# A routed layer on one core: the expert's bias moves from TensorE to VectorE, and a row copy moves between scatters

## The chip, the cores and the metric

The kernel runs on one core of a Trainium2 chip. The metric is device time of one launch: the median of the runs, in microseconds (us). Of the kernel before, three runs took 2006.72, 2007.0 and 2008.46 us.

## The reference

A Mamba block with layer norms around it comes first, then a layer in which every sequence position is sent to one of eight experts. The route depends on the position alone, so the four sequences of a batch share it. Cut to the second part, which is all that the change touches:

```
x = x + layernorm(mamba(layernorm(x)))          # [4, 2048, 256]
idx = argmax(scores(position, tile_sigs))       # one expert of 8 per position
y = einsum('bsd,tod->bsto', layernorm(x), W) + b
out = take(y, idx)                              # the expert's own row
result = x + layernorm(out)
```

## The kernel before

The Mamba part works through sixteen chunks of 512 tokens and takes most of the launch. The output of its last layer goes to a table in device memory, `x1_rows`, with one row per position that holds all four sequences (1024 numbers).

The routed part works on tiles of 128 positions, sorted by expert and filled up with empty row numbers where an expert has no multiple of 128. There are `NTILE` = 23 tiles; each has one expert and 128 x 4 tokens. Six of them are written out, twelve run in a hardware loop of two rounds of six, five are written out again (`tiles`). What each engine does for tile k, in its own order:

- GpSimd (POOL) issues the DMAs with row numbers. It gathers tile k+4 (L647), waits until tile k is finished (`o_done`), issues four scatters of it, one per sequence (L656), and copies the row numbers of tile k+5 into a small buffer (`set_row`, L642). That copy waits for the scatters of tile k-1, since it reuses their buffer; the gather after it waits for the copy (`row_set`).
- VectorE (DVE) finishes the output norm's factors of tile k-1 (L1389, L1391), takes the input norm's moments of tile k+2 as soon as that is gathered (L1375, L1382, L1384), takes the output moments of tile k's first two sequences out of PSUM (L1402), finishes the input norm's factors of tile k+2, adds the residual to tile k-1 (`add_x1`, L1413, 128x1024), and then takes tile k's other two sequences and their aggregates (L1402, L1382, L1384).
- ScalarE (ACT) takes the square roots (L825, L843), normalizes the output from PSUM into `go` (L849), copies transposes out of PSUM (L838) and normalizes the gathered input (L831).
- TensorE (PE) multiplies in two pairs of sequences (`po`, one PSUM bank each). Each pair begins with a product of a row of ones and the expert's bias, which fills the bank (L1094); four products with the expert's weights accumulate on it (L1098). Between the pairs it transposes tile k+1 (L1082). The expert's number is read into a register at each tile's start (L1089, `tile_exp`).

Semaphores order the engines; every engine runs its own list in order. `go` has three buffers. A buffer is written again when the scatters of the tile three back have landed; before, ScalarE waits for that in `o_apply`. The banks of `po` are free for tile k when ScalarE has normalized tile k-2 (`o_normed`).

The expert weights and biases are loaded by SyncE (SP) during the last chunk (L485, L486); the bias goes to one partition as 8 KB.

Of the kernel before, what the change touches and what calls it, by code (L numbers as in the profile page):

```python
# [139 lines left out]
def sandwich(nc, x, params_in, in_w, xp_w, dt_w, out_w, ln_w, ln_b, code, sigs, route_in, rows_in, norow_in,  # L140
# [9 lines left out]
    with ExitStack() as ctx:  # L150
# [105 lines left out]
        w_ffn = xc2[:, :, :, :].rearrange("p a b c -> p (a b c)").rearrange("p (e h o) -> p e h o", e=NE, h=NM)  # L256
        b_ffn = flat(xr)[0:1, 0:NE * DM].rearrange("p (e o) -> p e o", e=NE)
        ones_row = flat(xf)[0:1, 0:P]
        rows_of = [scratch[:, BATCH * DM * i:BATCH * DM * (i + 1)] for i in range(HB * ND * T // (BATCH * DM))]
# [68 lines left out]
        wf_loaded = sem("wf_loaded")  # L328
        ones_set = sem("ones_set")
        row_set = sem("row_set")  # L330
# [13 lines left out]
        g_evac = sem("g_evac")  # L344
        g_mult = sem("g_mult")
        o_stats = sem("o_stats")
        o_aggr = sem("o_aggr")
# [66 lines left out]
        def _(sp):  # L414
# [48 lines left out]
            for c in range(NCH):  # L463
                if c == 2:
                    sp.wait_ge(table_set, 16 * PJ)
                    sp.dma_start(tile_row[:], slots.rearrange("(k p) a -> p (k a)", p=P),
                                 allow_slow_non_contiguous=True).then_inc(table_read, 16)
                for g in range(G):
                    if g == 2 and c >= 3:
                        store_x1(c - 3)  # L470
                        load_xb(c - 2)
                    if g == 6 and c + 1 < NCH:
                        store_c(c + 1)
                    if g == 9 and c + 3 < NCH:
                        load_x(c + 3)
                    if G * c + g + 3 < G * NCH:
                        load_c(G * c + g + 3)
                    if g == 4 and c == NCH - 1:

                        sp.wait_ge(filled["T"], NM * NCH)  # L480
                        sp.dma_start(xf[:], x_ch[END]).then_inc(xf_loaded, 16)
                    if g == 8 and c == NCH - 1:

                        sp.wait_ge(skip_done, NT * NCH)
                        sp.dma_start(w_ffn, ffn_w).then_inc(wf_loaded, 16)  # L485
                        sp.dma_start(b_ffn, ffn_b).then_inc(wf_loaded, 16)  # L486
            store_x1(NCH - 3)
# [7 lines left out]
        def _(pool):  # L495
# [155 lines left out]

            def scatter(k, i):
                pool.wait_ge(o_done, k + 1)
                pool.sem_inc(scatter_due, 1)
                for b in range(BATCH):
                    nc.gpsimd.indirect_dma_start(  # L656
                        out=out_rows, out_offset=bass.IndirectOffsetOnAxis(ap=row[i][:], axis=0),
                        in_=go[i % 3][:, DM * b:DM * (b + 1)], in_offset=None, element_offset=b * SEQ * DM,
                        bounds_check=last_row, oob_is_err=False).then_inc(scattered[i], 16)
# [10 lines left out]
            def tile(k, turn_of, i, before, after):  # L670
                if after >= GATHER_AHEAD:
                    gather(k + GATHER_AHEAD, (i + GATHER_AHEAD) % GB)
                scatter(k, i)
                if after > GATHER_AHEAD:
                    ahead = i + GATHER_AHEAD + 1
                    set_row(k + GATHER_AHEAD + 1, turn_of + ahead // GB, ahead % GB)

            tiles(pool, tile)

        @block.scalar  # L680
        def _(act):
# [162 lines left out]

            def o_apply(k, turn_of, i):
                act.wait_ge(o_shifted, k + 1)
                wait(act, scattered[(i - 3) % GB], 16 * BATCH * (turn_of + (i >= 3)))
                for b in range(BATCH):
                    nc.scalar.activation(go[i % 3][:, DM * b:DM * (b + 1)],  # L849
                                         po[i % 2][b // 2][:, DM * (b % 2):DM * (b % 2 + 1)], ACT.Identity,  # L850
                                         bias=o_shift[:, b:b + 1], scale=o_rs[:, b:b + 1]).then_inc(o_normed, 1)
# [9 lines left out]
            def tile(k, turn_of, i, before, after):  # L861
                if before > 0:
                    o_root(k - 1)
                    o_apply(k - 1, turn_of - (i == 0), (i - 1) % GB)
                if after > 1:
                    g_root(k + 2)
                if after > 0:
                    g_evacuate(k + 1, i + 1)
                if after > 1:
                    g_apply(k + 2, (i + 2) % GB)  # L870

            tiles(act, tile)
            o_root(NTILE - 1)
            o_apply(NTILE - 1, (NTILE - 1) // GB, (NTILE - 1) % GB)

        @block.tensor
        def _(pe):
# [195 lines left out]

            pe.wait_ge(wf_loaded, 32)
            pe.wait_ge(ones_set, 1)

# [11 lines left out]
            def tile(k, turn_of, i, before, after):  # L1088
                e = pe.value_load(tile_exp[0:1, bass.ds(k, 1)], min_val=0, max_val=NE - 1)  # L1089
                pe.wait_ge(g_evac, NM * (k + 1))  # L1090
                wait(pe, o_normed, BATCH * (k - 1))
                for pair in range(2):
                    both = po[i % 2][pair][:, :].rearrange("p (b o) -> p b o", b=2)
                    nc.tensor.matmul(both, ones_row, b_ffn[:, bass.ds(e, 1), :].broadcast_to([1, 2, DM]), start=True,  # L1094
                                     stop=False)
                    for b in (2 * pair, 2 * pair + 1):
                        for h in range(NM):
                            last = nc.tensor.matmul(both[:, b % 2, :], gT[i % 2][:, h, P * b:P * (b + 1)],  # L1098
                                                    w_ffn[:, bass.ds(e, 1), h, :], start=False,
                                                    stop=(b % 2 == 1 and h == NM - 1))  # L1100
                    last.then_inc(g_mult, 1)
# [6 lines left out]
        def _(dve):  # L1108
# [258 lines left out]

            dve.wait_ge(end_x1, NT)
            nc.vector.memset(ones_row, 1.0).then_inc(ones_set, 1)

# [25 lines left out]
            def g_invert(k):  # L1396
                invert(k, g_mv, g_rs, g_std, g_shift, g_rooted, g_normed, g_rstd, g_shifted)

            def o_stat(k, i, b):
                wait(dve, o_aggr, BATCH * k)  # L1400
                dve.wait_ge(g_mult, 2 * k + b // 2 + 1)
                nc.vector.bn_stats(o_stat_sb[:, b, :],  # L1402
                                   po[i % 2][b // 2][:, DM * (b % 2):DM * (b % 2 + 1)]).then_inc(o_stats, 1)

# [14 lines left out]

            def tile(k, turn_of, i, before, after):  # L1420
                if before > 0:
                    o_invert(k - 1)
                if after > 1:
                    g_stat(k + 2, turn_of + (i + 2) // GB, (i + 2) % GB)
                    g_aggregate(k + 2)
                o_stat(k, i, 0)
                o_stat(k, i, 1)
                if after > 1:
                    g_invert(k + 2)
                if before > 0:  # L1430
                    add_x1(k - 1, (i - 1) % GB)
                o_stat(k, i, 2)
                o_stat(k, i, 3)
# [68 lines left out]
```

## Time and profile before

| | |
|---|---|
| median of three runs | 2007.0 us |
| the profiled execution | 2004.51 us |
| its span, first to last instruction | 2002.7 us |
| busy: PE, DVE, ACT, POOL | 1892.9, 1751.0, 1761.5, 1678.4 us |
| routed part | from 1796 us to the end |

The busy shares of the whole span (95% for PE) come from the Mamba part above all; what the routed part is bound by has to be read from a timeline and a chain of waits of its own stretch. In a timeline, a row gives start and length, and in brackets the idle time of that engine just before and what ended it.

### The profile page before, as it was taken

How to read it: one execution, taken by the hardware profiler on the slowest of the kernel's cores; microseconds unless marked ns; L12 is line 12 of the kernel's file. 1: busy time of each engine (PE TensorE's matmuls, PEld its weight loads, DVE VectorE, ACT ScalarE, POOL GpSimd, SP SyncE). 2: the span in 40 equal slices, each digit the busy share in tenths (PEclk: the TensorE clock that was granted, in tenths of full speed). 3: DMA queues.
4: the chain of work that ended last, by engine and by line, in shares of the span. 5: the costliest groups of instructions: out<-in, count | busy, mean ns of one | idle time of the engine just before them, and what ended most of it. 6: DMA issues, size and time to landing. Idle time of an engine off the chain costs nothing. (4 is left out here: it accounts for less than half of the span.)

```text
span 2002.7 us, 33722 instructions
## 1 busy us (share of the span) xinstructions
PE 1892.9 (95%) x11880; PEld 1443.3 (72%) x11881; DVE 1751.0 (87%) x2521; ACT 1761.5 (88%) x2880; POOL 1678.4 (84%) x945
## 2 busy tenths in 40 slices
PE   7889999999999999999999999999999998958996
PEld 4567778787777777777778787777777777745654
DVE  5888999999989999999999999989899998866675
ACT  2998999999999999999999999999999998846665
POOL 0598797989898998989898989898998989773766
PEclk9999999999999999999999999999999999988999
DMA  2111111121112111021212111211121110322231
GB/s 75 58 49 43 49 39 42 48 68 45 65 48 67 47 59 57 30 86 33 80 38 75 38 65 43 70 48 65 48 65 37 40 62 32 127 69 68 96 103 50
DMA packets 75844, 116.52 MB, mean 58 GB/s; under 512 B 12901, under 2 KB 38001, under 8 KB 75393
## 3 DMA queue, kind: packets, MB, share of 16 engines
q1 hardware_dynamic: 67442, 97.61, 15.6%
q0 software_dynamic: 8240, 16.81, 2.6%
q8 instruction: 94, 1.54, 0.3%
q14 instruction: 68, 0.56, 0.1%
HBM read 100.72 MB, written 20.99 MB: 61 GB/s over the span
## 5 line engine op out<-in xcount | busy, mean ns | idle before, releaser
L573 POOL TENSOR_TENSOR hb<-hb,cc 128x2048 f32<-128x2048 f32 x255 | 1161.1, 4556 | 57.6 <-DVE hb L1184 37.0
L1184 DVE TENSOR_TENSOR_SCAN hb<-dA,state,bx 128x512 f32<-128x512 f32 x768 | 946.8, 1265 | 68.4 <-PE bx L958 66.5
L734 ACT ACTIVATE dA<-dt,neg_a 128x512 f32<-128x512 f32 x1024 | 732.3, 715 | 40.7 <-DVE hb L1184 37.7
L746 ACT ACTIVATE v<-uT,bT 128x512 f32<-128x512 f32 x1020 | 726.5, 712 | 0.0
L958 PEld LDWEIGHTS bx<-params,v 128*128 128x128 f32 x4096 | 479.7, 141 | 291.3 <-issue 152.9
L958 PE MATMUL bx<-params,v 128*128 128x128 f32 x4096 | 622.1, 276 | 37.5 <-ACT v L746 20.2
L974 PE MATMUL y<-params,hb 128*128 128x128 f32 x4080 | 591.6, 274 | 7.7 <-POOL hb L573 7.6
L974 PEld LDWEIGHTS y<-params,hb 128*128 128x128 f32 x4080 | 475.6, 142 | 10.4 <-POOL hb L573 9.7
L1184 DVE TENSOR_TENSOR_SCAN hb<-dA,bx 128x512 f32<-128x512 f32 x256 | 301.2, 1207 | 39.0 <-PE bx L958 38.3
L907 PE MATMUL turn<-xr,conv_diag 128*128 128x512 f32 x384 | 187.0, 598 | 3.7 <-DVE xc L1139 3.7
L656 POOL DMA_INDIRECT out<-dt,row x92 | 92.4, 1005 | 59.9 <-DVE dt L1413 34.7
L902 PE MATMUL turn<-xnT,w_in 128*128 128x512 f32 x256 | 128.6, 612 | 0.9 <-DVE xnT L1151 0.9
L926 PE MATMUL turn<-xnT,w_in 128*128 128x512 f32 x256 | 128.5, 594 | 0.0
L938 PE MATMUL turn<-w_out,yg 128*128 128x256 f32 x480 | 123.5, 380 | 0.0
L566 POOL COPY state<-hb 128x4 f32<-128x4 f32 x192 | 36.5, 190 | 101.7 <-DVE hb L1184 100.5
L907 PEld LDWEIGHTS turn<-xr,conv_diag 128*128 128x128 f32 x384 | 63.9, 192 | 39.2 <-issue 33.9
L938 PEld LDWEIGHTS turn<-w_out,yg 128*128 128x128 f32 x480 | 81.8, 190 | 6.1
L691 ACT ACTIVATE xc<-turn,cb_half 128x512 f32<-128x512 f32 x64 | 43.7, 682 | 38.8 <-DVE turn L1134 37.8
L537 POOL TENSOR_TENSOR spt<-dt,xc 128x512 f32<-128x512 f32 x60 | 75.6, 1284 | 0.0
L531 POOL TENSOR_TENSOR dt<-dt,spt 128x512 f32<-128x512 f32 x60 | 74.7, 1282 | 0.0
L965 PE MATMUL y<-skip_diag,xc 128*128 128x128 f32 x512 | 68.0, 276 | 0.0
L965 PEld LDWEIGHTS y<-skip_diag,xc 128*128 128x128 f32 x512 | 62.2, 192 | 0.5 <-DVE yg L1173 0.3
(171 smaller groups left out, 2118.5 us busy)
## 6 DMA issues: line engine op xcount, KB each, us to landing
cc<-c_scratch SPq DMA_DIRECT2D x256, 256.0 KB, 3.2
xf<-in_x SPq DMA_DIRECT2D x17, 512.0 KB, 3.6
xb<-in_x SPq DMA_DIRECT2D x15, 512.0 KB, 4.8
x_rows<-ob SPq DMA_DIRECT2D x15, 512.0 KB, 3.2
xc<-in_ffn_w SPq DMA_DIRECT2D x1, 2048.0 KB
out<-dt,row POOLq DMA_INDIRECT x92, 2.4
w_in<-in_in_w SPq DMA_DIRECT2D x1, 1024.0 KB, 6.9
w_out<-in_out_w SPq DMA_DIRECT2D x1, 512.0 KB, 5.6
```

Source lines behind the costliest of these rows:

```text
L573: nc.gpsimd.tensor_tensor(hb[:, g % HB], hb[:, g % HB], cc[:, j % NCC:j % NCC + 1, :].broadcast_to([P, ND, T]), ALU.mult).then_inc(hc_done, 1)
L656: nc.gpsimd.indirect_dma_start(out=out_rows, out_offset=bass.IndirectOffsetOnAxis(ap=row[i][:], axis=0), in_=go[i % 3][:, DM * b:DM * (b + ...
L734: nc.scalar.activation(dA[:, unit % NDA, :], dt[c % 2][:, d, :], ACT.Exp, scale=neg_a[:, d, g:g + 1]).then_inc(da_done, 1)
L746: nc.scalar.activation(v[j % NV][:, m, :], uT[:, m, :], ACT.Copy, scale=bT[k % 2][:, m, s:s + 1]).then_inc(v_done, 1)
L902: last = nc.tensor.matmul(dst[:], w_in[:, i, P * d:P * (d + 1)], xnT[k % NX][:, i, :], start=(i == 0), stop=end)
L907: last = nc.tensor.matmul(dst[:], conv_diag[:, d, i, :], xr[:, d, i + 1:i + 1 + T], start=(i == 0), stop=end)
L926: last = nc.tensor.matmul(dst[:], w_in[:, i, col:col + P], xnT[k % NX][:, i, :], start=(i == 0), stop=end)
L938: nc.tensor.matmul(o, yg[:, b, P * m:P * (m + 1)], w_out[:, b, :], start=(b == 0), stop=False)
L958: last = nc.tensor.transpose(bx[unit % 2][:, P * m:P * (m + 1)], v[j % NV][:, m, P * d:P * (d + 1)], eye[:])
L965: last = nc.tensor.matmul(y[m][:, P * d:P * (d + 1)], xc[c % 2][:, d, P * m:P * (m + 1)], skip_diag[:, d, :], start=(d == 0), stop=False)
L974: last = nc.tensor.matmul(y[m][:, P * d:P * (d + 1)], hb[:, g % HB, d, P * m:P * (m + 1)], eye[:], start=False, stop=(n == UNITS - 1), is_ ...
L1184: nc.vector.tensor_tensor_scan(hb[:, g % HB, n % ND, :], dA[:, unit % NDA, :], bx[unit % 2][:], state[:, n:n + 1] if c % PER else 0.0, ALU ...
```

## The change

The bias no longer goes through TensorE. It is loaded to all 128 partitions (a broadcast DMA of 128 x 2048 numbers, 1 MB in SBUF). VectorE adds it while it takes the product out of PSUM: two operations of 128x512 per tile (`o_bias`), which write `go`. The output moments and ScalarE's normalization then read `go` in SBUF, and ScalarE normalizes in place. The waits move with it: the wait for the scatters of tile k-3 goes from ScalarE to VectorE, and TensorE's wait for a free bank is now for the bias addition of tile k-2. VectorE has to know the expert, so it reads the number into a register too.

Apart from that, GpSimd copies the row numbers between the second and the third scatter of a tile, no longer after the fourth.

```diff
-        b_ffn = flat(xr)[0:1, 0:NE * DM].rearrange("p (e o) -> p e o", e=NE)
-        ones_row = flat(xf)[0:1, 0:P]
+        b_ffn = flat(xr)[:, 0:NE * DM].rearrange("p (e o) -> p e o", e=NE)
...
-                        sp.dma_start(b_ffn, ffn_b).then_inc(wf_loaded, 16)
+                        sp.dma_start(b_ffn, ffn_b.broadcast_to([P, NE, DM])).then_inc(bf_loaded, 16)
...
             def tile(k, turn_of, i, before, after):
                 if after >= GATHER_AHEAD:
                     gather(k + GATHER_AHEAD, (i + GATHER_AHEAD) % GB)
-                scatter(k, i)
+                pool.wait_ge(o_done, k + 1)
+                pool.sem_inc(scatter_due, 1)
+                scatter(k, i, range(0, 2))
                 if after > GATHER_AHEAD:
                     ahead = i + GATHER_AHEAD + 1
                     set_row(k + GATHER_AHEAD + 1, turn_of + ahead // GB, ahead % GB)
+                scatter(k, i, range(2, BATCH))
...
-            def o_apply(k, turn_of, i):
+            def o_apply(k, i):
                 act.wait_ge(o_shifted, k + 1)
-                wait(act, scattered[(i - 3) % GB], 16 * BATCH * (turn_of + (i >= 3)))
                 for b in range(BATCH):
-                    nc.scalar.activation(go[i % 3][:, DM * b:DM * (b + 1)],
-                                         po[i % 2][b // 2][:, DM * (b % 2):DM * (b % 2 + 1)], ACT.Identity,
+                    nc.scalar.activation(go[i % 3][:, DM * b:DM * (b + 1)], go[i % 3][:, DM * b:DM * (b + 1)], ACT.Identity,
                                          bias=o_shift[:, b:b + 1], scale=o_rs[:, b:b + 1]).then_inc(o_normed, 1)
...
-                wait(pe, o_normed, BATCH * (k - 1))
+                wait(pe, biased, 2 * (k - 1))
                 for pair in range(2):
                     both = po[i % 2][pair][:, :].rearrange("p (b o) -> p b o", b=2)
-                    nc.tensor.matmul(both, ones_row, b_ffn[:, bass.ds(e, 1), :].broadcast_to([1, 2, DM]), start=True,
-                                     stop=False)
...
+            def o_bias(k, turn_of, i, pair, e):
+
+                dve.wait_ge(g_mult, 2 * k + pair + 1)
+                wait(dve, scattered[(i - 3) % GB], 16 * BATCH * (turn_of + (i >= 3)))
+                nc.vector.tensor_tensor(by_batch(go[i % 3])[:, 2 * pair:2 * pair + 2, :],
+                                        po[i % 2][pair][:, :].rearrange("p (b o) -> p b o", b=2),
+                                        b_ffn[:, bass.ds(e, 1), :].broadcast_to([P, 2, DM]), ALU.add).then_inc(biased, 1)
+
             def o_stat(k, i, b):
                 wait(dve, o_aggr, BATCH * k)
-                dve.wait_ge(g_mult, 2 * k + b // 2 + 1)
-                nc.vector.bn_stats(o_stat_sb[:, b, :],
-                                   po[i % 2][b // 2][:, DM * (b % 2):DM * (b % 2 + 1)]).then_inc(o_stats, 1)
+                dve.wait_ge(biased, 2 * k + b // 2 + 1)
+                nc.vector.bn_stats(o_stat_sb[:, b, :], go[i % 3][:, DM * b:DM * (b + 1)]).then_inc(o_stats, 1)
...
             def tile(k, turn_of, i, before, after):
+                e = dve.value_load(tile_exp[0:1, bass.ds(k, 1)], min_val=0, max_val=NE - 1)
                 if before > 0:
                     o_invert(k - 1)
...
+                o_bias(k, turn_of, i, 0, e)
                 o_stat(k, i, 0)
                 o_stat(k, i, 1)
...
+                o_bias(k, turn_of, i, 1, e)
                 o_stat(k, i, 2)
                 o_stat(k, i, 3)
```

How VectorE's list changes in the middle of a tile, from the aggregates of the gathered input to the residual. `turn0` is the PSUM bank of the first pair, `dt0` and `dt1` hold `go`, `xr` the biases; first before, then after:

```order
L1382 BN_AGGR mv<-stats 128x2 [waits g_stats,g_shifted]
L1382 BN_AGGR mv<-stats 128x2 x3
L1384 TENSOR_SCALAR mv<-mv 128x4 [waits g_aggr]
L1402 BN_STATS stats<-turn0 128x6 [waits g_mult,o_aggr] x2
L1389 RECIPROCAL rstd<-state 128x4 [waits g_normed,g_rooted]
L1391 SCALAR_TENSOR_TENSOR state<-mv,rstd 128x4 [waits g_rstd]
L1413 TENSOR_TENSOR dt0<-dt0,hb 128x1024 [waits o_normed]
L1402 BN_STATS stats<-turn1 128x6 [waits g_mult,o_aggr] x2
```

The same place of VectorE's list after the change:

```order
L1377 BN_AGGR mv<-stats 128x2 [waits g_stats,g_shifted]
L1377 BN_AGGR mv<-stats 128x2 x3
L1379 TENSOR_SCALAR mv<-mv 128x4 [waits g_aggr]
L1398 ISA [waits scattered2,g_mult]
L1398 TENSOR_TENSOR dt1<-turn0,xr 128x512
L1405 BN_STATS stats<-dt1 128x6 [waits biased,o_aggr] x2
L1384 RECIPROCAL rstd<-state 128x4 [waits g_normed,g_rooted]
L1386 SCALAR_TENSOR_TENSOR state<-mv,rstd 128x4 [waits g_rstd]
L1415 TENSOR_TENSOR dt0<-dt0,hb 128x1024 [waits o_normed]
L1398 TENSOR_TENSOR dt1<-turn1,xr 128x512 [waits scattered2,g_mult]
L1405 BN_STATS stats<-dt1 128x6 [waits biased,o_aggr] x2
```

One bias addition stands ahead of each pair's moments, and one of the two stands ahead of the residual. The moments now wait for VectorE's own addition.

At the end of a tile, VectorE's list before goes from the output aggregates straight to the next tile's factors:

```order
L1382 BN_AGGR mv<-stats 128x2 [waits o_stats,o_shifted]
L1382 BN_AGGR mv<-stats 128x2 x3
L1384 TENSOR_SCALAR mv<-mv 128x4 [waits o_aggr]
L1389 RECIPROCAL rstd<-state 128x4 [waits o_normed,o_rooted]
L1391 SCALAR_TENSOR_TENSOR state<-mv,rstd 128x4 [waits o_rstd]
```

After, the register load of the expert's number and its bounds check stand there:

```order
L1377 BN_AGGR mv<-stats 128x2 [waits o_stats,o_shifted]
L1377 BN_AGGR mv<-stats 128x2 x3
L1379 TENSOR_SCALAR mv<-mv 128x4 [waits o_aggr]
L1423 TENSOR_LOAD tile_exp
L1423 ISA x2
L1384 RECIPROCAL rstd<-state 128x4 [waits o_normed,o_rooted]
L1386 SCALAR_TENSOR_TENSOR state<-mv,rstd 128x4 [waits o_rstd]
```

The load is queued between the last operation of one tile and the operation that waits for ScalarE's square root.

GpSimd's list in two successive tiles before (`row3` is the row-number buffer of one tile, `dt0` its output):

```order
L656 DMA out<-dt0,row3 8192x256 [waits o_done]
L656 DMA out<-dt0,row3 8192x256 x3
L642 COPY row2<-tile_row 128x1 [waits scattered2]
L647 DMA hb<-x1_rows,row2 128x1024 [waits row_set]
L656 DMA out<-dt0,row4 8192x256 [waits o_done]
L656 DMA out<-dt0,row4 8192x256 x3
```

and after:

```order
L654 DMA out<-dt0,row3 8192x256 [waits o_done]
L654 DMA out<-dt0,row3 8192x256
L642 COPY row2<-tile_row 128x1 [waits scattered2]
L654 DMA out<-dt0,row3 8192x256 x2
L647 DMA hb<-x1_rows,row2 128x1024 [waits row_set]
L654 DMA out<-dt0,row4 8192x256 [waits o_done]
L654 DMA out<-dt0,row4 8192x256
```

Two scatters now stand between the copy and the gather that reads the copied numbers.

## Rows read from the trace of the kernel before

**Rows 1.** Busy time by stretch: length, PE, PEld, DVE, ACT, POOL, clock, DMA

```profile
1826.00:1976.00 150.00, 140.26 (x537) 90.22 (x537) 108.02 (x439) 101.19 (x230) 105.28 (x112) 0.94 0.28 91
```

**Rows 2.** Timeline of POOL: start, length, line, operation, idle before and its cause

```profile
1897.12 1.22 POOL L647 DMA_INDIRECT hb<-x_rows,row  x1 [0.82 <-POOL row L642]
...
1898.64 1.01 POOL L656 DMA_INDIRECT out<-dt,row  x1 [0.30 <-issue]
...
1904.55 1.06 POOL L647 DMA_INDIRECT hb<-x_rows,row  x1 [0.82 <-POOL row L642]
1906.87 1.01 POOL L656 DMA_INDIRECT out<-dt,row  x1 [1.26 <-DVE dt L1413]
...
1912.77 1.50 POOL L647 DMA_INDIRECT hb<-x_rows,row  x1 [0.82 <-POOL row L642]
```

**Rows 3.** Timeline of DVE, one tile and the start of the next

```profile
1837.85 1.40 DVE L1375 BATCH_NORM_STATS2 stats<-hb 128x6 f32<-128x256 f32 x4 [2.65 <-DMA hb<-x_rows,row]
1839.44 0.38 DVE L1382 BATCH_NORM_AGGREGATE mv<-stats 128x2 f32<-128x6 f32 x4 [0.19 <-DVE stats L1375]
...
1843.46 0.17 DVE L1384 TENSOR_SCALAR mv<-mv 128x4 f32<-128x4 f32 x1
1843.90 0.18 DVE L1389 RECIPROCAL rstd<-state 128x4 f32<-128x4 f32 x1 [0.27 <-ACT state L843]
...
1844.20 1.08 DVE L1375 BATCH_NORM_STATS2 stats<-hb 128x6 f32<-128x256 f32 x3
```

**Rows 4.** Chain that ended last, two tiles of it: start, length, what

```profile
1912.77 4.81 DMA hb<-x_rows,row
...
1928.61 4.84 DMA hb<-x_rows,row
```

**Rows 5.** Single lines: count, then min/median/max in ns, first and last start

```profile
L1168 DVE TENSOR_TENSOR yg<-turn,zs x60: 655/667/692, 205.1 to 1715.0; 128x512 f32<-128x512 f32 x60
...
L849 ACT ACTIVATE dt<-y,state,rstd x48: 555/564/571, 1821.5 to 1991.1; 128x256 f32<-128x256 f32 x48
...
L831 ACT ACTIVATE hb<-hb,state,rstd x92: 583/592/613, 1803.7 to 1975.8; 128x256 f32<-128x256 f32 x92
```

**Rows 6.** The register load on TensorE's queue, line L1089, same columns

```profile
L1089 PEldq TENSOR_LOAD <-tile_exp x23: 298/306/497, 1806.0 to 1977.5; - x23
L1089 PEldq SEQ_ASSERT  x23: 18/18/28, 1806.8 to 1978.0; - x23
```

**Rows 7.** Timeline of PE: the first tile, and a tile after a gap

```profile
1809.69 2.07 PE L1094 MATMUL y<-xr,xf 1*128 x2 [1.79 <-ACT xnT L838]
1811.69 3.73 PE L1098 MATMUL y<-xc,xnT 128*128 x8
1815.25 1.04 PE L1082 MATMUL y<-params,hb 128*128 128x128 f32 x8
...
1817.27 1.99 PE L1098 MATMUL y<-xc,xnT 128*128 x8
...
1905.43 1.11 PE L1094 MATMUL y<-xr,xf 1*128 x2 [1.75 <-ACT xnT L838]
1906.47 2.91 PE L1098 MATMUL y<-xc,xnT 128*128 x8
```

**Rows 8.** Timeline of DVE: the residual additions of tiles 0, 19 and 22

```profile
1824.41 1.22 DVE L1413 TENSOR_TENSOR dt<-dt,hb 128x1024 f32<-128x1024 f32 x1
...
1974.10 1.22 DVE L1413 TENSOR_TENSOR dt<-dt,hb 128x1024 f32<-128x1024 f32 x1
...
1987.52 0.76 DVE L1402 BATCH_NORM_STATS2 stats<-y 128x6 f32<-128x256 f32 x2 [0.51 <-PE y L1098]
...
1991.69 1.25 DVE L1413 TENSOR_TENSOR dt<-dt,hb 128x1024 f32<-128x1024 f32 x1 [2.00 <-ACT dt L849]
```

**Rows 9.** The page: SP's queue (packets, MB, share of 16 engines), and scatters (us to landing)

```profile
q1 hardware_dynamic: 67442, 97.61, 15.6%
...
out<-dt,row POOLq DMA_INDIRECT x92, 2.4
```

More of the change, by code:

```diff
@@ L328, in sandwich @@
         wf_loaded = sem("wf_loaded")
-        ones_set = sem("ones_set")
+        bf_loaded = sem("bf_loaded")
         row_set = sem("row_set")
@@ L345, in sandwich @@
         g_mult = sem("g_mult")
+        biased = sem("biased")
         o_stats = sem("o_stats")
@@ L650, in gather, with scatter @@
                     bounds_check=last_row, oob_is_err=False).then_inc(gathered[i], 16)
[L652 to L655, printed above, removed]
+            def scatter(k, i, batches):
+                for b in batches:
                     nc.gpsimd.indirect_dma_start(
@@ L863, in tile @@
                     o_root(k - 1)
-                    o_apply(k - 1, turn_of - (i == 0), (i - 1) % GB)
+                    o_apply(k - 1, (i - 1) % GB)
                 if after > 1:
@@ L873, in _ @@
             o_root(NTILE - 1)
-            o_apply(NTILE - 1, (NTILE - 1) // GB, (NTILE - 1) % GB)
+            o_apply(NTILE - 1, (NTILE - 1) % GB)
         @block.tensor
@@ L1072, in _ @@
             end_project(3)
-            pe.wait_ge(wf_loaded, 32)
-            pe.wait_ge(ones_set, 1)
+            pe.wait_ge(wf_loaded, 16)
             def transposes(k, i):
@@ L1098, in tile @@
                             last = nc.tensor.matmul(both[:, b % 2, :], gT[i % 2][:, h, P * b:P * (b + 1)],
-                                                    w_ffn[:, bass.ds(e, 1), h, :], start=False,
-                                                    stop=(b % 2 == 1 and h == NM - 1))
+                                                    w_ffn[:, bass.ds(e, 1), h, :], start=(h == 0),
+                                                    stop=(h == NM - 1))
                     last.then_inc(g_mult, 1)
@@ L1366, in _ @@
             end_invert2(NT - 1)
-            dve.wait_ge(end_x1, NT)
-            nc.vector.memset(ones_row, 1.0).then_inc(ones_set, 1)
+            dve.wait_ge(bf_loaded, 16)
             def g_stat(k, turn_of, i):
```

## The prediction

> **What bounds the kernel now.** The change lies in the routed part, the last 206 us of the 2002.7 us span, so I read that stretch alone: the busy times by stretch, the timelines of GpSimd and VectorE, and then the chain of waits. In the steady stretch TensorE is the busiest engine, 140.26 of 150 us [rows 1]; one is tempted to conclude that taking work off it must help. The other views say otherwise. The reader is to look at what repeats from tile to tile. The residual addition of tile 0 starts at 1824.41 and that of tile 19 at 1974.10 [rows 8]: 149.69 us for 19 tiles, 7.88 us each. The chain of waits runs in that stretch through a gather, VectorE, and GpSimd's scatters, and comes back to a gather two tiles later: 1912.77 to 1928.61, 15.84 us or 7.92 per tile [rows 4]. That is the bound. TensorE is not in the loop; it has gaps of up to 1.75 us in which it waits for ScalarE [rows 7].
>
> Two engines stand close behind. GpSimd needs 7.43 us for a tile in which it waits for no other engine, gather to gather, 1897.12 to 1904.55; in the tile after it, it waited 1.26 us for the residual [rows 2]. VectorE needs 6.35 us for a tile without a wait for data, 1837.85 to 1844.20; ahead of that tile it had stood still 2.65 us for a gather [rows 3]. So VectorE has 7.88 - 6.35 = 1.53 us a tile to spare. Whether the change costs time is decided by how much of VectorE's new work fits there.
>
> **The change part by part.** *VectorE, added.* Two additions of 128x512 per tile, PSUM plus SBUF into SBUF. The nearest row is the gate's product, the same operand kinds and the same shape: 667 ns at the median of 60 [rows 5]. The biases come through a repeated operand with an address from a register, which no row shows; half of the residual's 1.22 us [rows 8] bounds it at 0.61 below, the slower end of the gate's rows plus a register step at 0.75 above. I take 0.67. Each addition is followed by moments that wait for VectorE's own semaphore; where this happens today, the aggregate behind the moments stands 0.19 us idle [rows 3]. Between 0 and 0.19 per pair; I take 0.19, the row of the same kind of wait. Two additions and two waits: 1.72 us. The moments themselves read SBUF now and keep their length.
>
> *VectorE, the register load.* On TensorE's queue one load takes 306 ns at the median; from the load's start to that of the bounds check, with register steps between, it is 0.8 us in the first tile and 0.5 in the last [rows 6]. On VectorE it is queued after the last small operation of a tile, and what follows waits for ScalarE's square root anyway: 1843.46 to 1843.90, 0.44 us from operation to operation [rows 3]. What sticks out is 0.06 to 0.36 us, or nothing if the load begins earlier; I take 0.15, nearer to the usual load. The Trainium skill (DMA: Bandwidth & Descriptors, Latency and other measured facts) gives a floor of about 600 ns for such a load. By that, 0.3 us more than the usual 0.5, some 0.36 us would stick out and the forecast would come to about 2020; this trace's own loads take 306 ns and decide.
>
> VectorE's tile becomes 6.35 + 1.72 + 0.15 = 8.22 us, which is above 7.88: VectorE is the new bound, and its wait for gathers goes to about zero.
>
> *The gather loop.* It contains one of the two additions and its own wait (0.86), since the first pair's stands ahead of the residual. It loses the gap between copy and gather: the gather stood 0.82 us behind the copy [rows 2], and with two scatters between them I take what stands between a gather and the scatter behind it, 0.30 [rows 2], so 0.52 off. The copy stays in the loop. 15.84 + 0.86 - 0.52 = 16.18, 8.09 per tile: just under VectorE's own 8.22, so no help either way.
>
> *GpSimd.* 7.43 - 0.52 = 6.91 us per tile: no bound. Its copy now waits for the previous tile's scatters with a gather and two scatters of some 1.3 us since then; they land 2.4 us after issue [rows 9], so it finds them done.
>
> *TensorE.* A tile loses two bias products, 2 x 1.11, and is left with 2 x 1.99 + 1.04 = 5.0 us [rows 7]. That shortens nothing in the loop.
>
> *ScalarE* reads SBUF in place of PSUM: 592 instead of 564 ns [rows 5], 0.11 us for four. Hidden in the steady stretch, in the path at the end.
>
> *The wait for the scatters of tile k-3* now stands on VectorE ahead of the bias addition, with the moments, the residual and so GpSimd's next scatter queued behind it. Those scatters are issued some 6 us after the residual of tile k-3, land 2.4 us later, and are asked for about 13 us after it (two tiles of 8.2 less the half tile between addition and residual): 4 us to spare, cost nothing.
>
> *The bias load* moves 1 MB through SP's queue during the last chunk. That queue moved 97.61 MB in 15.6% of the span [rows 9], 3.2 us per MB. It lies some 70 us ahead of its first use, and the loads behind it are issued ahead of need: nothing, or 3.2 us if all of it showed.
>
> *Sum.* Steady: 19 x (8.22 - 7.88) = +6.5 us. End: the last three tiles have no gather; their residuals are 17.59 us apart, 1974.10 to 1991.69 [rows 8], and TensorE sets part of that (0.51 us wait). Without that wait a tile is 5.42 us from its second moments to its residual's end, 1987.52 to 1992.94; plus one addition and wait 0.86, ScalarE 0.11, the load 0.15 gives 6.54. The other addition lies beside ScalarE's normalization. 3 x 6.54 - 17.59 = +2.0. Start: the first tile's two bias products (2.07 and about 1.1) go, but up to 1 us of that is given back because the next transposes (1.04) fall in the slow start of the clock; before tile 0's residual VectorE gets two additions with waits and a load, 1.9. Together -0.3, between -1.4 and +0.6. In all 6.5 + 2.0 - 0.3 = +8.2. Against the profiled execution's 2004.5 that is 2012.7; that execution lay 2.5 us under the median, so on the median's scale 2007.0 + 8.2 = 2015.
>
> The bounds: with additions of 0.61, no waits and no load, the gather loop rules, (15.84 + 0.61 - 0.52)/2 = 7.97, so 19 x 0.09 + 3 x 0.28 - 1.4 = +1.1 us, 2008. With 0.75, full waits and 0.36 of load, 8.59 per tile: 13.5 + 2.9 + 0.6 = +17, 2024; with the whole bias load 2027.
>
> **The rivals.** *A, faster: the gather loop gains more than VectorE loses.* The copy no longer delays the gather, and a gather that meets the residual addition is drawn out, 1.50 instead of 1.06 us [rows 2], which a longer tile would avoid. Loop: (15.84 - 0.52 - 0.44)/2 = 7.44 if VectorE's additions hid entirely. For that VectorE's tile must stay below about 7.5, so each addition with its wait below 0.58; the decisive point, for 4 us of gain, is 7.57 per tile. At 7.5: 19 x (-0.38) + 2.0 - 0.3 = -5.5, 2001.5. Against it: the 667 ns row alone exceeds that. Chance 0.07.
>
> *B, no difference.* VectorE's own-semaphore wait and the load cost nothing, 6.35 + 1.34 = 7.69, and the gather loop rules: (15.84 + 0.67 - 0.52)/2 = 8.0. 19 x 0.12 + 3 x 0.27 - 0.3 = +2.8, 2010. For it: 0.19 is seen behind moments, never behind an addition. Chance 0.17.
>
> *C, much slower: the clock.* After the gap of 1.75 us the products took 2.91 instead of 1.99 us, and in the first tile 3.73, which is the low of the two levels, 1.2 GHz [rows 7]; the mean granted clock of the stretch is 0.94 [rows 1]. With 5.0 of 8.2 us busy the gaps grow to 3 us in every tile. At the low level a tile is 2 x 3.73 + 2.08 = 9.5 us; TensorE becomes the bound as soon as more than about 70% of a tile runs there. All of it: 19 x 1.66 + some 5 at the end, about 2044. Against it: a TensorE that is the bound has no gaps. The Trainium skill (TensorE: Matmul & The Clock Gate, What's actually happening) says that the default state is throttled and activity releases the throttle; by that rule taking work off TensorE can cost time, which speaks against this change. Chance 0.06.
>
> **How the numbers follow.** The forecast, VectorE as the bound, has 0.70; its own range is 2009 to 2022. A difference of 0.2%, 4 us, is about what a measurement of this kernel can tell from none. Slower by more: the forecast but for its lowest part (0.65) and C: 0.71. Within: B and that part, 0.22. Faster: A, 0.07. The range of 8 in 10 is 2007 to 2023: it takes in B and nearly all between the bounds, and leaves out A and C.
>
> **What would show it.** In the profile after: VectorE's rows from gathered moments to gathered moments 8.2 us apart with almost no wait for a gather; bias additions of 0.67 us and 0.19 idle behind each; the first small operation of a tile later than 0.44 us after the last one; GpSimd's gap before gathers down from 0.82 to 0.30, and a wait for the residual in every tile; final residuals 6.5 us apart. The prediction is wrong if VectorE still waits for gathers in most tiles (B), if residuals come less than 7.6 us apart (A), or if VectorE waits for TensorE at a clock near one half (C).

## The result and the profile after

The changed kernel takes 2023.64 us at the median of four runs (2021.4 to 2024.32), the kernel before 2006.86 in four runs beside them (2006.23 to 2008.46): a ratio of 1.008, with a 95% interval of 1.0063 to 1.0098. It is slower by 16.8 us. The forecast was 8.2 us slower, 2015; the median lies 0.6 us above the upper end of the forecast's range of 2007 to 2023. Direction and bound came out as forecast; the size is twice the forecast's, and the half that was not forecast has causes that the forecast did not name. The profiled execution took 2021.4 us, 2.2 under the median, as that of before lay 2.5 under its own.

The busy times of the changed kernel in the stretch of [rows 1], same columns:

```profile
1826.00:1976.00 150.00, 95.46 (x414) 74.56 (x413) 118.84 (x426) 94.73 (x205) 89.01 (x103) 0.89 0.27 86
```

TensorE fell from 140.26 to 95.46 us and VectorE rose only from 108.02 to 118.84, and still the kernel is slower. The sum of a stretch does not name the bound; what repeats from tile to tile does. The residual additions of tiles 0, 10, 11, 19 and 22 in VectorE's timeline, which answer to [rows 8]:

```profile
1822.74 1.22 DVE L1415 TENSOR_TENSOR dt<-dt,hb 128x1024 f32<-128x1024 f32 x1
...
1907.31 1.22 DVE L1415 TENSOR_TENSOR dt<-dt,hb 128x1024 f32<-128x1024 f32 x1
...
1921.11 1.22 DVE L1415 TENSOR_TENSOR dt<-dt,hb 128x1024 f32<-128x1024 f32 x1
...
1988.83 1.22 DVE L1415 TENSOR_TENSOR dt<-dt,hb 128x1024 f32<-128x1024 f32 x1
...
2008.52 1.23 DVE L1415 TENSOR_TENSOR dt<-dt,hb 128x1024 f32<-128x1024 f32 x1 [2.14 <-ACT dt L849]
```

The reader is to see three lengths here. Tile 0 is 1.7 us earlier than before (1824.41). From tile 0 to tile 19 it is 166.09 us, before 149.69: 16.4 us more. From tile 19 to 22 it is 19.69, before 17.59: 2.1 more. The first and the last of these all but cancel, so nearly the whole loss lies in the 19 tiles. And between tiles 10 and 11 lie 13.80 us, where every other pair of that stretch lies 8.15 to 9.06 apart.

Next, one tile of the written-out part in VectorE's timeline, from one residual addition to the next; it answers to [rows 3]:

```profile
1839.10 1.22 DVE L1415 TENSOR_TENSOR dt<-dt,hb 128x1024 f32<-128x1024 f32 x1
1840.24 0.68 DVE L1398 TENSOR_TENSOR dt<-turn,xr 128x512 f32<-128x512 f32 x1
1841.03 0.75 DVE L1405 BATCH_NORM_STATS2 stats<-dt 128x6 f32<-128x256 f32 x2
...
1842.38 0.17 DVE L1379 TENSOR_SCALAR mv<-mv 128x4 f32<-128x4 f32 x1
1843.10 0.18 DVE L1384 RECIPROCAL rstd<-state 128x4 f32<-128x4 f32 x1 [0.55 <-ACT state L844]
...
1845.39 0.17 DVE L1379 TENSOR_SCALAR mv<-mv 128x4 f32<-128x4 f32 x1
1845.58 0.69 DVE L1398 TENSOR_TENSOR dt<-y,xr 128x512 f32<-128x512 f32 x1
...
1847.32 1.22 DVE L1415 TENSOR_TENSOR dt<-dt,hb 128x1024 f32<-128x1024 f32 x1
```

The tile takes 8.22 us, and no wait in it is longer than 0.55 us. VectorE is the bound. The bias addition takes 0.68 to 0.69 us; from its end to the start of the moments it is 0.11 (1840.92 to 1841.03). From L1379 to L1384, the place of the register load, it is 0.72 us, before 0.44 [rows 3]. The same instructions in the hardware loop, at the end of its first round and the start of its second:

```profile
1902.12 0.17 DVE L1379 TENSOR_SCALAR mv<-mv 128x4 f32<-128x4 f32 x1
1902.98 0.18 DVE L1384 RECIPROCAL rstd<-state 128x4 f32<-128x4 f32 x1 [0.69 <-ACT state L844]
...
1905.28 0.17 DVE L1379 TENSOR_SCALAR mv<-mv 128x4 f32<-128x4 f32 x1
1905.56 0.69 DVE L1398 TENSOR_TENSOR dt<-turn,xr 128x512 f32<-128x512 f32 x1
...
1910.58 0.17 DVE L1379 TENSOR_SCALAR mv<-mv 128x4 f32<-128x4 f32 x1
1916.63 0.18 DVE L1384 RECIPROCAL rstd<-state 128x4 f32<-128x4 f32 x1 [5.88 <-issue]
```

In the loop the load's place is 0.86 us long instead of 0.72, and the step to a bias addition 0.28 (1905.28 to 1905.56) instead of 0.19. That makes 8.46 us of 8.22. The last row is the 13.80 us pair: 5.88 us of idle time ahead of the first instruction of the second round, with no engine that it waited for. The chain of waits (start, length, what; "DVEq" is VectorE's own queue) shows what stood there:

```profile
1910.67 0.07 DVEq L405
1910.74 2.81 issue
1913.55 0.07 DVEq L405
1913.62 2.24 issue
1915.86 0.32 DVEq L1423
```

L405 is the loop's own counting. After it nothing is issued for 2.81 us, then one step of 0.07, then nothing for another 2.24, and then comes the register load (L1423).

The other engines did what was forecast of them. GpSimd's timeline, which answers to [rows 2]:

```profile
1897.59 1.04 POOL L647 DMA_INDIRECT hb<-x_rows,row  x1 [0.30 <-issue]
1900.88 1.00 POOL L654 DMA_INDIRECT out<-dt,row  x1 [2.25 <-DVE dt L1415]
...
1903.16 0.23 POOL L642 COPY row<-tile_row 128x1 int32 x1
```

The gap ahead of the gather is 0.30 instead of 0.82, GpSimd waits for the residual, and the copy between the scatters takes 0.23. Two waits of GpSimd and VectorE in the routed part (waiting instruction, what it waited for: us, times, longest):

```profile
POOL out L654 <- DVE dt L1415: 75.2, 23, 22.3
...
DVE stats L1370 <- DMA hb<-x_rows,row: 9.1, 1, 9.1
```

GpSimd waits for the residual in each of 23 tiles. VectorE waits for a gather once, for the first one; before, that wait stood ahead of whole tiles [rows 3].

### The profile page after: what moved, and what is told of

Its sections match the earlier page's. It is cut to its first block and busy times, and to the rows that moved or that the text cites. A ratio compares the mean times of both kernels' runs of the same rounds, so it can differ in the third digit from the quotient of the medians.

```text
span 2019.5 us, 33706 instructions
## 1 busy us (share of the span) xinstructions
PE 1851.0 (92%) x11788; PEld 1434.0 (71%) x11789; DVE 1781.6 (88%) x2567; ACT 1766.5 (87%) x2880; POOL 1670.7 (83%) x945
## 5 line engine op out<-in xcount | busy, mean ns | idle before, releaser
L1094 PE MATMUL y<-xc,xnT 128*128 x192 | 54.1, 433 | 28.7 <-ACT xnT L839 28.7
L1094 PE MATMUL turn<-xc,xnT 128*128 x176 | 49.3, 430 | 31.0 <-ACT xnT L839 31.0
```

## The experiments

The theory: VectorE's tile is the bound; it is made of the additions, their waits, a register load longer than forecast, the loop's register work, and one stall at the jump. Rivals: the gather loop sets the pace; TensorE's relief matters; the stall comes from the loop's length, or from the change's instructions at the jump. Beside these runs the kernel before took 2006.5 us.

**The row copy alone.** The kernel before with the copy between the scatters; the bias stays on TensorE.

```diff
-                scatter(k, i)
+                pool.wait_ge(o_done, k + 1)
+                pool.sem_inc(scatter_due, 1)
+                scatter(k, i, range(0, 2))
...
+                scatter(k, i, range(2, BATCH))
```

> The kernel before with only the row copy moved between second and third scatter; the bias stays on TensorE. Theory (the gather loop of two tiles is the bound before): its 15.84 us lose the gap of 0.52 us, and perhaps 0.44 us where a gather met the residual addition, so 7.44 to 7.66 us per tile instead of 7.88, 4 to 8 us faster than the kernel before. Rival (GpSimd's copy lies beside the bound): no difference.

It took 2000.9 us, ratio 0.9965 (0.9954 to 0.9976). Tiles 0 and 19:

```profile
1826.69 1.22 DVE L1414 TENSOR_TENSOR dt<-dt,hb 128x1024 f32<-128x1024 f32 x1
...
1970.61 1.22 DVE L1414 TENSOR_TENSOR dt<-dt,hb 128x1024 f32<-128x1024 f32 x1
```

143.92 us for 19 tiles, 7.57 each instead of 7.88. The gather loop did bound the kernel before, and this part of the change makes it faster. The loop of two tiles lost 0.61 us; the prediction had 0.52.

**The bias alone.** The changed kernel with all four scatters ahead of the copy again.

```diff
-                scatter(k, i, range(0, 2))
+                scatter(k, i, range(0, BATCH))
...
-                scatter(k, i, range(2, BATCH))
```

> The changed kernel with the row copy back behind the fourth scatter, so the bias on VectorE alone. Theory (VectorE's own list is the bound): the gather loop of 15.84 + 0.86 us stays under two VectorE tiles, so the same time as the changed kernel within 2 us, some 16 us slower than before. Rival (the gather loop is the bound after, too): 0.26 us more per tile, 5 us slower than the changed kernel.

2022.72 us, 1.0081 (1.0067 to 1.0095), the same as with the copy moved. So the gather loop is no bound once VectorE has the bias: the 5.6 us that the copy is worth alone are lost. The stall at the jump is there too, 5.9 us.

**VectorE's list written out**, without a hardware loop on that engine.

```diff
-            tiles(dve, tile)
+            for k in range(NTILE):
+                tile(k, k // GB, k % GB, k, NTILE - 1 - k)
```

> The changed kernel with VectorE's list alone written out for all 23 tiles, no hardware loop on it. Theory (5.4 us are lost once where VectorE's loop jumps back, and 0.25 to 0.35 us per loop tile go into register work that VectorE, now the bound, can't hide): the stall of 5.9 us is gone from VectorE's timeline, tiles are 8.2 us throughout, 8 to 9 us faster than the changed kernel, about 2015. Rival (that idle time is a wait for another engine): it stays, 2023.

2013.89 us, 1.0037 (1.0023 to 1.0051), 9.7 us under the changed kernel. Tiles 0 and 19:

```profile
1825.06 1.22 DVE L1415 TENSOR_TENSOR dt<-dt,hb 128x1024 f32<-128x1024 f32 x1
...
1982.04 1.22 DVE L1415 TENSOR_TENSOR dt<-dt,hb 128x1024 f32<-128x1024 f32 x1
```

156.98 us for 19 tiles, 8.26 each: the stall is gone, and most tiles are 8.18 to 8.20 long. What the hardware loop costs the changed kernel is 166.09 - 156.98 = 9.1 us.

**The register load later**, behind the wait for the square root, with the input moments issued ahead of it.

```diff
-                e = dve.value_load(tile_exp[0:1, bass.ds(k, 1)], min_val=0, max_val=NE - 1)
...
+                e = dve.value_load(tile_exp[0:1, bass.ds(k, 1)], min_val=0, max_val=NE - 1)
+                if after > 1:
```

> The changed kernel with the register load of the expert's number behind the issue of the input moments (1.4 us of work) in place of the tile's start. Theory (the load sticks out by 0.28 us in written-out tiles and 0.42 in loop tiles): it is hidden, the gap between the last small operation and the next tile's first goes back to 0.44 us; 0.1 us per written-out tile (the gather loop of 8.09 us then holds) and 0.3 to 0.4 per loop tile come back, 4 to 7 us faster than the changed kernel. Rival (the gap is ScalarE's square root, or the load only moves): no difference.

2013.61 us, 1.0033 (1.0021 to 1.0046), 10 us under the changed kernel, more than the 4 to 7 expected. Written-out tiles are 7.93 long, loop tiles 8.04. The expected gain was cut off at the gather loop's 8.09, and that floor does not exist: the tiles ran below it. In the traces the 19 tiles are 158.29 us long instead of 166.09 and the last three 0.5 us shorter; the profiled executions lie only 7.3 us apart, and what the medians show beyond that is not placed. The stall at the jump is still there:

```profile
DVE rstd L1384 <- issue: 5.3, 1, 5.3
```

**Both**, the load later and the list written out: the edits of the last two runs together.

> The changed kernel with VectorE's list written out and the register load behind the issue of the input moments. Theory (jump, register work of the loop, and the load's part that sticks out are separate costs): the two gains add but for the loop tiles' register work, which is in both; tiles of 7.9 to 8.0 us throughout, 2013.9 less 21 x 0.25, about 2008.5, a little slower than the kernel before. Rival (both experiments took away the same thing): 2013 to 2014.

2007.9 us, 1.0008 (0.9999 to 1.0017): level with the kernel before. Load and loop are separate costs, which add up but for what is in both: the 19 tiles are 151.46 us long, 14.6 less than in the changed kernel, where the two runs alone took off 9.1 and 7.8. The loop's own work at the load is in both. Most tiles take 7.91 us, which is again under 8.09. That is the written-out tile of 6.35 with two additions and their waits, and no load.

**The bias products kept on TensorE** beside the additions on VectorE: each pair begins with the product of ones and the bias as before, and the following product overwrites it, so that it only costs TensorE's time.

```diff
+                    nc.tensor.matmul(both, ones_row, b_ffn[0:1, bass.ds(e, 1), :].broadcast_to([1, 2, DM]), start=True,
+                                     stop=True)
```

> The changed kernel, but TensorE still computes the two bias products per tile into the bank; the real products then overwrite them, so that VectorE's bias stays the only one. Theory (TensorE is off the bound after the change and the work taken off it gained nothing): within 2 us of the changed kernel, 2022 to 2025, at a higher granted clock. Rival (the lower clock or the shorter tile of TensorE decides): by the clock, faster than the changed kernel by 2 us or more; by TensorE's tile, 2.2 us more per tile, slower by 10 us or more.

2023.75 us, 1.008 (1.0067 to 1.0094). By its time this is the changed kernel again, but the profile, of an execution 3.2 us over the median, shows differences of both signs. Tiles 0, 10, 11, 19 and 22:

```profile
1830.71 1.22 DVE L1423 TENSOR_TENSOR dt<-dt,hb 128x1024 f32<-128x1024 f32 x1
...
1915.30 1.22 DVE L1423 TENSOR_TENSOR dt<-dt,hb 128x1024 f32<-128x1024 f32 x1
...
1924.31 1.22 DVE L1423 TENSOR_TENSOR dt<-dt,hb 128x1024 f32<-128x1024 f32 x1
...
1991.73 1.22 DVE L1423 TENSOR_TENSOR dt<-dt,hb 128x1024 f32<-128x1024 f32 x1
...
2014.17 1.23 DVE L1423 TENSOR_TENSOR dt<-dt,hb 128x1024 f32<-128x1024 f32 x1 [2.14 <-ACT dt L851]
```

The pair at the jump is 9.01 us apart: no stall. Tile 0 comes 8 us later, and the last three tiles take 22.44 us instead of 19.69. The edit also put one instruction more ahead of VectorE's loop (it sets the row of ones), which led to the last three runs. How much TensorE's relief is worth by itself is read in the first of them.

**A longer loop.** The stall stands at the jump of a loop of 269 instructions; the loop before has 205 and none. The kernel before with eleven idle semaphore increments more per loop tile, 271 instructions:

```diff
+                if before == after == NTILE:
+                    for _ in range(11):
+                        dve.sem_inc(padding, 1)
```

> The kernel before with eleven semaphore increments that nothing waits for in each loop tile of VectorE's list, so that its loop has 271 instructions in place of 205 (the changed kernel's has 269); no register load, no bias addition. Theory (the stall at the jump comes from the length of the loop or where it lies, as instructions are fetched again): VectorE stands still about 5 us where its loop jumps back; of that 1 us is covered by its wait for a gather, so 3 to 5 us slower than the kernel before. Rival (the stall belongs to the register load or the bias additions): no stall, within 1.5 us of the kernel before.

2006.59 us, 1.0 (0.9991 to 1.0009), and no stall. The theory that the length decides fell.

**The loop one place later.** What the stalled kernels share is where VectorE's loop lies in its list of instructions, counted from 0 in the built programs, from the branch that enters the loop, right ahead of its first instruction, to the one that jumps back: 3007 to 3276 in the changed kernel and with the bias alone, and 3007 to 3277 with the later load. Without a stall: 2964 to 3169 in the kernel before, 2964 to 3235 in the longer loop, and 3008 to 3277 with the products kept. So one increment, ahead of a wait in which VectorE idles 9 us:

```diff
+            dve.sem_inc(padding, 1)
             dve.wait_ge(bf_loaded, 16)
```

> The changed kernel with one semaphore increment more on VectorE, ahead of its wait for the bias table (9 us before its first gather), which nothing waits for; it moves VectorE's whole loop by one place, from instructions 3007 to 3276 to 3008 to 3277, and leaves its 269 instructions as they are. Theory of the place (the loop's first instruction lies behind a boundary that its body crosses again, so that the jump back has to fetch two pieces of the program; in the kernel that kept the bias products the same loop lay one place later and showed no stall): the 5.9 us of idle time at the jump shrink to under 1 us, the first residual add behind the jump comes 8.5 to 9.1 us after the one ahead of it instead of 13.8, and the time falls by 4 to 6 us against the changed kernel, to 2017.5 to 2019.5. Rival (the stall belongs to what the change put into the loop, the two bias adds or the register load, or the kept products hid it by making VectorE wait elsewhere): the stall stays at 5 to 6 us and the time at 2022 to 2024.

2017.65 us, 1.005 (1.0036 to 1.0063): 6.0 us under the changed kernel by one idle instruction. Tiles 0, 10, 11, 19 and 22:

```profile
1825.26 1.22 DVE L1417 TENSOR_TENSOR dt<-dt,hb 128x1024 f32<-128x1024 f32 x1
...
1909.81 1.22 DVE L1417 TENSOR_TENSOR dt<-dt,hb 128x1024 f32<-128x1024 f32 x1
...
1918.83 1.22 DVE L1417 TENSOR_TENSOR dt<-dt,hb 128x1024 f32<-128x1024 f32 x1
...
1986.26 1.22 DVE L1417 TENSOR_TENSOR dt<-dt,hb 128x1024 f32<-128x1024 f32 x1
...
2005.96 1.23 DVE L1417 TENSOR_TENSOR dt<-dt,hb 128x1024 f32<-128x1024 f32 x1 [2.14 <-ACT dt L850]
```

9.02 us at the jump instead of 13.80, and 161.00 for the 19 tiles instead of 166.09. The stall is worth 5.1 us in the trace. The queue that moves instructions, between 1866 and 1976 us (packets, MB, share), in the changed kernel:

```profile
q14 instruction: 8, 0.07, 0.2%
```

and with the loop one place later:

```profile
q14 instruction: 3, 0.02, 0.1%
```

Without the stall the queue moves five packets fewer, as few as in the kernel before (3).

This run also settles the kept products, since the loop lies at the same place there: 161.02 us for 19 tiles against 161.00. TensorE's relief is worth nothing where VectorE is the bound. It is worth something at the two ends, where VectorE waits for TensorE. The medians, 2023.75 and 2017.65, differ by 6.1 us; in the profiled executions, which lie 8.2 apart, the last three tiles differ by 2.7 us (22.44 and 19.70), and tile 0 by 5.4, of which 2.0 is a later first gather. With the products kept, VectorE waits 6.11 and 3.12 us for TensorE ahead of its first two additions instead of 4.11 and 1.68, and 2.67 ahead of its last, where it did not wait.

**The stall put into the kernel before.** The longer loop of the kernel before, with 43 idle increments ahead of the routed part, so that it lies at 3007 to 3278:

```diff
+            for _ in range(43):
+                dve.sem_inc(padding, 1)
```

> The kernel before with its VectorE loop lengthened by the eleven increments a tile as in the run of that kind, and 43 increments ahead of the routed part, in time in which VectorE waits for its first gather: the loop then lies at 3007 to 3278, as in the changed kernel. It has no bias add on VectorE, no register load and the row copies in their old order. Theory of the place: the jump back stalls VectorE by 5 to 6 us; since VectorE has spare time in the loop before (108 of 150 us), 3 to 5.5 us of it reach the end, and the time is 2009 to 2012. Rival (the change's own instructions cause the stall): no stall, 2006 to 2007.5.

2011.56 us, 1.0023 (1.0014 to 1.0032). The wait:

```profile
DVE rstd L1393 <- issue: 5.2, 1, 5.2
```

The kernel before gets the stall, without a bias addition or a register load on VectorE.

**One place later again**: 44 increments instead of 43, the loop at 3008 to 3279.

> The same with 44 increments ahead instead of 43: the loop lies at 3008 to 3279. Theory of the place: one place later the stall is gone, and the time is that of the lengthened loop without padding, 2006 to 2007.5; between this run and the one with 43 lies one instruction and 3 to 5.5 us. Rival: both have the same time, within 1 us.

2006.12 us, 0.9998 (0.9988 to 1.0007), and no such wait. One idle instruction more makes the kernel 5.4 us faster. The rival, the change's own instructions as the cause, is refuted.

**The gather earlier.** Last, a version without the bias on VectorE: the row copy as in the change, and the gather moved ahead of the fourth scatter, with five gathers ahead in place of four.

```diff
-            for k in range(GATHER_AHEAD):
+            for k in range(GATHER_AHEAD + 1):
...
+                scatter(k, i, range(2, 3))
+                if after > GATHER_AHEAD:
+                    gather(k + GATHER_AHEAD + 1, ahead % GB)
+                scatter(k, i, range(3, BATCH))
```

> The kernel before with the row copy between second and third scatter and, beyond it, the gather that reads the copied numbers between third and fourth scatter (five gathers at the start in place of four); the bias stays on TensorE. Theory (the gather loop is still the bound with the row copy alone): the loop loses one scatter of 1.29 us, 6.9 us per tile, and TensorE with 2 x 1.99 + 2 x 1.11 + 1.04 = 7.24 us and its hand-over becomes the bound at 7.3 to 7.5 us per tile: 2 to 5 us faster than with the row copy alone, 1996 to 1999. Rival (TensorE or GpSimd is the bound already with the row copy alone): no difference from it, 2001.

1991.1 us, 0.9925 (0.9911 to 0.9938): faster than both kernels, by 15.4 and 32.5 us, and faster than the 1996 to 1999 expected. Its busy times:

```profile
1826.00:1976.00 150.00, 145.21 (x585) 93.20 (x583) 117.67 (x471) 108.44 (x247) 116.51 (x122) 0.99 0.30 98
```

and two residual additions, tiles 0 and 19:

```profile
1825.30 1.22 DVE L1415 TENSOR_TENSOR dt<-dt,hb 128x1024 f32<-128x1024 f32 x1
...
1958.94 1.22 DVE L1415 TENSOR_TENSOR dt<-dt,hb 128x1024 f32<-128x1024 f32 x1
```

7.03 us per tile. Here TensorE is nearly full at a clock of 0.99, with the bias products on it. It goes from tile to tile without a wait for most of the stretch, for instance from 1881.61 to 1888.44, 6.83 us: the expected 7.24 added up products whose times overlap. So TensorE is close to being the bound in this version; whether taking the bias off it would pay here was not run.

## Why the prediction came out as it did

**The bound before** was named rightly. The gather loop set 7.88 us; the copy alone took it to 7.57, and the prediction's rule that TensorE's busy share does not decide held: the kept products cost 0.02 us over 19 tiles.

**VectorE's tile**, forecast 8.22, measured 8.22 in the written-out tiles. The terms did not hold one by one. An addition took 0.69 us, forecast 0.67. The wait behind it was 0.11, forecast 0.19. The load added 0.28 (0.72 for 0.44 us), forecast 0.15. The sum by the measured terms is 6.35 + 2 x (0.69 + 0.11) + 0.28 = 8.23: misses of opposite sign, so that the agreement to the last digit is luck. The additions and the load, from their single lines (count, ns min/median/max, first and last start; they answer to [rows 5, 6]):

```profile
L1398 DVE TENSOR_TENSOR dt<-y,xr x24: 682/691/692, 1813.4 to 2003.4; 128x512 f32<-128x512 f32 x24
...
L1423 DVEq TENSOR_LOAD <-tile_exp x23: 300/318/569, 1806.5 to 1999.1; - x23
L1423 DVEq SEQ_ASSERT  x23: 23/23/35, 1807.3 to 1999.6; - x23
```

The load itself takes 318 ns, near the 306 of TensorE's queue, and from its start to that of the bounds check it is 0.8 us in the first tile and 0.5 in the last, as there [rows 6]. The prediction's 0.06 to 0.36 holds the measured 0.28; the 0.15 taken out of it was too low. The Trainium skill (DMA: Bandwidth & Descriptors, Latency and other measured facts) gives about 600 ns for such a load; 318 was measured, so it was not that which made the load stick out. That its place made the cost is shown by the later load: 7.93 us per tile.

**The step that failed is the steady sum, 19 x (8.22 - 7.88) = +6.5 us.** It gave the tile of the written-out part to all 19 tiles, while twelve run in the hardware loop; measured were +16.4. In the changed kernel's thirteen pairs from the loop's entry on (1855.53 to 1972.39, 116.86 us) the excess over 8.22 is 10.0 us. 5.4 of it is the stall at the jump: with the loop one place later the same pairs take 111.45 us (1858.38 to 1969.83; 0.3 of the gain is lost again in another pair, so that 5.1 is left of it over the 19 tiles). The other 4.6 are the entry and the loop's register work, some 0.24 us in a typical tile (0.14 at the load, 0.09 ahead of an addition). 6.5 + 4.6 + 5.4 = 16.5. The prediction had no term for either. [Rows 3] is a written-out tile, but the same place in the loop of the kernel before looks no different:

```profile
1883.46 0.17 DVE L1384 TENSOR_SCALAR mv<-mv 128x4 f32<-128x4 f32 x1
1883.90 0.18 DVE L1389 RECIPROCAL rstd<-state 128x4 f32<-128x4 f32 x1 [0.27 <-ACT state L843]
```

It is 0.44 us here, too. The loop's extra time stands at the instructions that the change brings, the load and the additions with an address from a register, and no row of before has these on VectorE. The nearest sign was on TensorE's queue, where the load (L1089) has one operation more in the loop, 32 ns each, seen 8 times from 1869.1 to 1941.6 us. The stall could not be seen in any row of before.

**The gather loop**, forecast 8.09 per tile, is less: tiles of 7.91 ran with it. The copy alone shows 7.57 per tile, and half of one addition and wait as measured, 0.40, makes 7.97. The 0.06 or more that is left was not settled; part of the addition may lie beside the gather.

**The end** was forecast at 3 x 6.54 = 19.6 us and took 19.69, though as 6.94, 6.52 and 6.23 and not as three equal tiles. **The start** was forecast at -0.3, and tile 0 came 1.7 us earlier; but among the kernels with the bias on VectorE and no product kept, tile 0's residual starts between 1822.74 and 1825.26, so one execution can't tell these apart. **GpSimd, ScalarE and the wait for the scatters of tile k-3** showed no cost: the gap and the wait for the residual are as forecast. **The bias load** left no trace either: the last small operation on the first gathered tile starts at 1803.67 on VectorE, before at 1803.54.

**The rivals.** A, the gather loop's gain wins, needed VectorE's tile below 7.57; it was 8.22, and the gain of the copy showed only where VectorE keeps its old work. B, no difference, failed with the load. C, the clock, did not come about although the clock fell: 0.89 for 0.94, which is what the rule quoted from the Trainium skill (TensorE: Matmul & The Clock Gate, What's actually happening) says of less work. TensorE's timeline has longer gaps than [rows 7]:

```profile
1898.38 1.99 PE L1094 MATMUL turn<-xc,xnT 128*128 x8 [1.96 <-ACT xnT L839]
...
1906.93 2.45 PE L1094 MATMUL y<-xc,xnT 128*128 x8 [2.93 <-ACT xnT L839]
```

No one waited for the slower products in the steady stretch; VectorE's waits for TensorE were 4.9 us in all, three of them, at the two ends.

## What to carry to other kernels

Work that moves to an engine is priced in every form in which that engine runs it, in the hardware loop as well as in the written-out tiles, and the register load that comes with it is set where the engine waits anyway; here its place was worth 8 us over the 19 tiles. When an engine idles at a loop's jump with no releaser in the profile, move the loop by a few idle instructions before anything else is blamed. A busy share near full names no bound by itself: at 140.26 of 150 us TensorE was not what the tiles waited for. The version that beats both kernels only asks for its gathers earlier and keeps the work on the engine that looked full; only there, at 145.21, does that engine come close to setting the pace.

## What the runs showed of the hardware that was not expected

The place of a hardware loop in an engine's list costs or saves 5 us at one jump. Loops of 269 to 271 instructions stalled when entered at place 3007 (four kernels: 5.2 to 5.9 us of idle time, with two stretches of 2.78 to 2.87 and 2.24 to 2.33 us without issue in each) and did not when entered at 3008 (three kernels) or at 2964 (one). With the stall the instruction queue moved 8 packets between 1866 and 1976 us, in each of the four kernels, and 3 to 5 without. The Trainium skill (Runtime: NRT & Kernel Launch, Instruction fetch mechanics) says that instructions are held in two blocks of 256, and that a taken branch to a block which is not held has to fetch it before anything goes on. The runs agree if a boundary lies between places 3008 and 3009: the stalled loops begin at 3008, right behind the entry, just ahead of it, and end behind the next one, 256 further, which makes three blocks; one place later it is two. The two stretches without issue would then be two fetches; that and the place of the boundary are inferences, and the second boundary was not tried by itself.

An indirect DMA that GpSimd issues is drawn out where it begins together with VectorE's residual addition. In the kernel with the earlier gather, GpSimd's timeline has two gathers:

```profile
1873.73 1.04 POOL L647 DMA_INDIRECT hb<-x_rows,row  x1 [0.30 <-issue]
...
1880.47 2.09 POOL L647 DMA_INDIRECT hb<-x_rows,row  x1 [0.30 <-issue]
```

The second one begins 0.05 us after a residual addition (1880.42, 1.22 us) and takes twice as long as the first, which had begun 0.41 us ahead of one (1874.14). [Rows 2] showed 1.50 for 1.06. The order of the two starts decides, by the trace of the kernel before: from 1826 us on, the six gathers that began 0.39 to 0.94 us after the start of a residual addition, while it ran, took 1.76 to 1.22 us, the later the shorter; the other twelve, which began before one or after its end, took 1.06 to 1.07, though some ran beside one for 0.9 us.
